# A decoder layer with routed experts: order of work at the start and at the end of the expert stage

## The diff under test

- The Silu table is loaded on ScalarE in the cross stage, ahead of the last tile's `st_e`, no longer behind the last `norm3`.
- The result of cross tile 6 is added to its input on VectorE (`x2_add`, no identity product on TensorE), not copied on ScalarE; its sums come ahead of `slots_first`.
- ScalarE copies all three strips of the first expert tile, VectorE none; ScalarE takes `mx_a(1)` ahead of the second tile's offsets. VectorE makes `token_at` ahead of its register loads and strips.
- TensorE multiplies out the unit ends behind `build(1, 2)` and three filler products, ahead of the third build; one more filler stands behind the last `st_f`. `find_first(1, 3)` comes ahead of the expert tiles.
- At the end `mx_c(8)` comes ahead of `mx_d(7)`, and VectorE copies the last strip of the last tile's down weights behind the sum of tile 7.

```diff
+WARM_UNITS = 3
-ADDED = range(2, 5)
+ADDED = (2, 3, 4, 6)
...
-            return 2 if n < BUILT else 0
+            return (3, 2)[n] if n < BUILT else 0
...
-                if t == ADDED.stop:
+                if t - 1 in ADDED:
                     act.wait_ge(s["x2_ready"], t)
...
+                    if (step, fn) == (NT + 2, x2_copy):
+                        nc.scalar.activation(warm_act[:], warm[:, 0:1], ACT.Silu)
...
-            nc.scalar.activation(warm_act[:], warm[:, 0:1], ACT.Silu)
             act.wait_ge(s["experts_in"], 32)
             act.wait_ge(s["experts_known"], 1)
-            act_offs = [strip_offsets(act, 0, 1, STRIPS - 1)]
+            act_offs = [strip_offsets(act, 0, 1, STRIPS)]
...
-            copy_gate_up(0, 1)
-            copy_gate_up(0, 2)
+            for j in range(1, STRIPS):
+                copy_gate_up(0, j)
             mx_a(0)
+            mx_a(1)
             act_offs.append(strip_offsets(act, 1, 1, STRIPS - 1))
-            mx_a(1)
...
+                    if step == NT + 2 and fn in (x2_add, ln3_sums, ln3_stats):
+                        continue
...
                 if step == TA + 4:
+                    x2_add(NT - 2)
+                    ln3_sums(NT - 2)
+                    ln3_stats(NT - 2)
                     slots_first()
...
-            for n in range(BUILT):
-                dve_offs[n] = strip_offsets(dve, n, STRIPS - 1, STRIPS)
-            copy_gate_up(0)
             at_places(TA, NT)
             dve.wait_ge(s["tokens_mm"], 1)
             v.tensor_copy(token_at[:], bank(0)[:, 0:NS]).then_inc(s["token_at_ready"], 1)
+            for n in range(BUILT):
+                dve_offs[n] = strip_offsets(dve, n, STRIPS - 1, STRIPS)
             copy_gate_up(1)
...
-                    copy_last_down(n, 2, STRIPS)
+                    copy_last_down(n, 2, 3)
...
+            copy_last_down(NS - 1, 3, STRIPS)
...
+                    if (step, fn) == (NT + 3, st_f):
+                        filler(1, 3)
...
-            build(1, 3)
+            build(1, 2)
+            filler(WARM_UNITS, 3)
             pe.wait_ge(s["ends_counted"], 1)
             mm(bank(4)[0:1, 0:NS * STRIPS], ends_past[:], ident[:, 0:NS * STRIPS]).then_inc(s["units_mm"], 1)
-            build(3, NT)
+            build(2, NT)
             find_first(0, 1)
             tokens(0, TA)
             tokens(TA, NT)
+            find_first(1, 3)
             filler(WARM_LAST, 3)
...
             mx_b(0)
-            find_first(1, 3)
             mx_b(1)
...
-                if n == NS - 1:
-                    mx_d(n - 2)
                 if n >= 3:
                     mx_c(n - 1)
                 if n == 2:
                     mx_d(1)
-                elif 4 <= n < NS - 1:
+                elif n >= 4:
                     mx_d(n - 2)
```

More of the change, by code:

```diff
@@ L1658, in mx_b @@
                 pe.wait_ge(s["gate_up_act"], sum(gate_up_on_act(k) for k in range(n + 1)))
-                pe.wait_ge(s["gate_up_copied"], sum(STRIPS - 1 - gate_up_on_act(k) for k in range(n + 1)))
+                if n >= 1:
+                    pe.wait_ge(s["gate_up_copied"], sum(STRIPS - 1 - gate_up_on_act(k) for k in range(n + 1)))
                 for start, base, name, free in ((0, 1, "gate_mm", "silu_done"), (I, 3, "up_mm", "hidden_ready")):
```

## The computation

```python
x = x + attn(layernorm(x), W_attn, b_attn, W_proj, b_proj)
x = x + xattn(layernorm(x), ctx, Wq, Wk, Wv, Wo, bo)
h = layernorm(x)
expert = argmax(h @ router_w.T)                 # one of 8 per token
for e in range(8):
    g, u = h @ gate_w[e].T, h @ up_w[e].T       # 352 wide
    y[expert == e] = (silu(g) * u) @ down_w[e].T
x = x + y
```

## Where the time went without the edit

| | |
|---|---|
| median of 3 runs | 178.13 us (178.12 to 179.08) |
| the profiled execution | 178.0 us, span 176.3 us |
| busy in the span | TensorE 157.8, VectorE 133.6, ScalarE 110.1, GpSimd 90.6 us |
| mean granted TensorE clock | 0.979 |
| last chain by engine | TensorE 73%, VectorE 10%, issue 5%, ScalarE 4%, GpSimd 3% |

### Its profile

One profiled execution on the slowest core, in us unless ns is written; L12 is line 12 of the kernel. 1 busy time (PEld: TensorE's weight loads), 2 busy tenths in 40 slices (PEclk: granted clock), 3 DMA queues, 4 the chain that ended last, 5 costly groups with the idle time before them and its releaser, 6 DMA issues.

```text
span 176.3 us, 4438 instructions
## 1 busy us (share of the span) xinstructions
PE 157.8 (89%) x1432; PEld 87.2 (49%) x1434; DVE 133.6 (76%) x531; ACT 110.1 (62%) x218; POOL 90.6 (51%) x186
## 2 busy tenths in 40 slices
PE   6699798999999999999989889899988878999950
PEld 2275376633353544444452437677884635456530
DVE  1866589898989889898827549979878667999820
ACT  3163666295849495867686744366769775887620
POOL 7275052755354444444447522578845047777642
PEclk9999999999999999999999999999998899999995
DMA  4998472620414232300000059911101113331100
GB/s 121 254 282 281 113 191 83 217 56 18 124 47 96 55 81 65 75 2 2 6 2 0 4 176 408 379 50 65 61 30 33 60 30 93 91 103 41 45 22 13
DMA packets 12627, 17.06 MB, mean 97 GB/s; under 512 B 1858, under 2 KB 9924, under 8 KB 12604
## 3 DMA queue, kind: packets, MB, share of 16 engines
q1 hardware_dynamic: 11404, 14.82, 28.1%
q0 software_dynamic: 800, 1.84, 3.5%
q10 hardware_dynamic: 400, 0.12, 0.4%
HBM read 12.97 MB, written 3.80 MB: 95 GB/s over the span
## 4 chain that ended last, share of the span: by engine, by line
PE 73%; DVE 10%; issue 5%; ACT 4%; POOL 3%; DMA 2%; DVEq 1%; ACTq 0%; POOLq 0%
PE ps L1212 62%; DVE scored L840 4%; PE ps L1382 3%; PE ps L1541 2%; DMA x_sb<-in_x 2%; ACT probs L492 1%; POOL xp L733 1%; PE ps L1651 1%; PE ps L1340 1%; PE ps L1674 1%; PE ps L1224 1%; ACT xp_t L399 1%; ACT xn_t L399 1%; PE ps L1676 1%; PE ps L1437 1%
## 5 line engine op out<-in xcount | busy, mean ns | idle before, releaser
L840 DVE CUSTOM_DVE_ANT_0 scored<-ps,late_keys 128x512 bf16<-128x512 f32 (+3 forms) x128 | 55.4, 487 | 4.5 <-PE ps L1212 3.7
L492 ACT ACTIVATE probs<-ps 128x1024 f32<-128x1024 f32 (+3 forms) x64 | 42.2, 707 | 18.2 <-PE ps L1212 17.8
L1212 PE MATMUL ps<-qk_sb 72*128 72x384 bf16 (+7 forms) x256 | 46.9, 301 | 1.9 <-ACT probs L492 0.7
L713 POOL TENSOR_SCALAR_AFFINE_SELECT probs<-probs 128x256 f32<-128x256 f32 x64 | 25.8, 409 | 33.7 <-ACT probs L492 32.9
L1212 PEld LDWEIGHTS ps<-qk_sb 74*128 74x128 bf16 (+1 forms) x256 | 19.8, 98 | 25.1 <-ACT probs L492 8.5
L1212 PE MATMUL ps<-probs,vg 128*32 128x512 f32 (+3 forms) x256 | 23.9, 444 | 0.7 <-ACT o_sb L399 0.5
L749 POOL DMA_INDIRECT probs<-rows_dram,token_at x10 | 11.2, 1116 | 10.3 <-DVE token_at L1188 7.5
L1178 DVE COPY qk_sb<-qk_sb 128x704 f32 x26 | 13.2, 555 | 2.0 <-issue 1.9
L1212 PE MATMUL ps<-qk_sb,routed_t 128*32 128x352 f32 (+1 forms) x160 | 13.6, 460 | 0.4 <-ACT routed_t L399 0.2
L755 POOL DMA_INDIRECT out<-probs,token_at x10 | 10.7, 1075 | 5.7 <-DVE probs L1157 3.6
L733 POOL TENSOR_TENSOR xp<-xe,xs_sum 128x512 f32<-128x512 f32 (+1 forms) x8 | 8.2, 1024 | 7.7 <-DVE xs_sum L965 7.6
(11 more groups left out here) (192 smaller groups left out, 290.0 us busy)
## 6 DMA issues: line engine op xcount, KB each, us to landing
qk_sb<-in_gate_up SPq DMA_DIRECT2D x1, 2816.0 KB, 10.3
qk_sb<-q_parts_dram SPq DMA_DIRECT2D x21, 96.0 KB
qk_sb<-k_parts_dram SPq DMA_DIRECT2D x21, 96.0 KB
qk_sb<-in_down SPq DMA_DIRECT2D x1, 1536.0 KB, 13.7
k_parts_dram<-part SPq DMA_DIRECT2D x4, 256.0 KB, 2.6
rows_dram<-row SPq DMA_DIRECT2D x8, 128.0 KB
q_parts_dram<-part SPq DMA_DIRECT2D x6, 128.0 KB, 2.5
x_sb<-in_x SPq DMA_DIRECT2D x2, 256.0 KB, 4.6
```

Source lines behind the costliest of these rows:

```text
L492: nc.scalar.activation(probs[:, kt, 2 * pair:2 * pair + 2, kt * P:T], ps[:, bk:bk + 2, kt * P:T], ACT.Exp, scale=float(DH) ** -0.5).then_i ...
L713: nc.gpsimd.affine_select(out=blk, in_=blk, compare_op=ALU.is_ge, fill=0.0, base=0, pattern=[[0, 2], [1, P]], channel_multiplier=-1)\
L840: read = v.tensor_tensor_reduce(out=scored[:, u % 3, keys], in0=bank(unit_bank(i, u))[:, keys], in1=late_keys[:, T - w:T], scale=1.0, scal ...
L1212: return nc.tensor.matmul(o, lhs, rhs, start=start, stop=stop)
```

## Timing with the edit

Change in run time: -0.66%.

The changed kernel took 176.94 us (median of 20 executions, 176.45 to 179.0), the kernel before 178.23 us (20 executions, 177.26 to 180.41): ratio 0.9934, interval 0.9911 to 0.9958, a gain of 1.2 us by the ratio and 1.3 us by the medians. The profiled execution of the changed kernel was one of its longest, 178.56 us, with a span of 176.7 us, longer than the 176.3 us profiled before.

A forecast was written before the change was run, and what follows sets the result against it. No single engine was taken as the limit at the hand-over and last three tiles: TensorE, ScalarE and VectorE wait for one another; between, TensorE is nearly full. 178.13 - 0.6 (head) - 0.6 (tail) = 176.9 us, range 175.9 to 178.2.

The forecast's parts named there:

- The end: Last tiles: transposing ahead of a down product hides a 0.72 us wait for ScalarE's copy; 0.6 us gained.
- The start: Hand-over from cross to expert stage: first expert product 0.3 to 0.9 us earlier, partly given back; about 0.6 us stays.
- The table load: Silu table load (1.28 us) moved into a 0.66 us ScalarE pause: last cross tile about 0.4 us later, strip copies freed.
- The unit ends: Counted ahead of the third build: some 0.7 us wait leaves the path, fillers return most; experts known perhaps 0.3 us earlier.
- The fillers: Filler products on TensorE around the builds: if they also hold the clock, the builds gain up to another 0.5 us.
- The way to the other side: Clock low through fillers, delayed last tile, VectorE's later loads and ScalarE's third strip eat the tail's gain: 178.3 us.

## Looking back

### Why the prediction was right, and which of its steps were not

The prediction was 176.9 us: 0.6 us gained where the cross stage hands over to the expert stage, and 0.6 us at the end. Measured were 176.94 against 178.23 us, ratio 0.9934. The end came as forecast and for the reason given. The start is shown to give 0.3 us, half of what was forecast, and by another path than the one named first; that the sum came out so exactly is in part luck. Times inside a trace are counted here from the start of the last cross tile's exponential, just ahead of the changed code.

**Main cause.** Two waits went away. At the end, transposing the hidden rows of tile 8 ahead of the down products of tile 7 hides TensorE's wait of 0.72 us for ScalarE: from the last Silu to the end of the span it is 9.70 to 9.79 us in the six traces that have the new order and 10.35 and 10.39 us in the two that have the old one, 0.6 us. At the start, VectorE's register loads (0.9 us) and its strip (0.5 us) no longer stand ahead of the last tokens' places, for which TensorE waited 0.88 us. With the split and order of the strip copies put back the first gate product starts 1.2 us later, the first Silu 0.85 us later, and the kernel took 178.69 us. Of those 0.85 us, 0.55 are register loads on TensorE that the change moved too and that cost on the old order; with these back in their old place as well the start is 0.3 us later at the first Silu. That run's time, 177.46 us on another chip, doesn't confirm the 0.3 us: its ratio to the kernel before is 0.9934, the changed kernel's own. The 0.3 us rest on the traces, and on executions whose clock shows no long fall: the changed kernel with the old end took 177.49 us there, the kernel before 177.78 us (5 and 19 executions).

**The end: right.** Predicted 0.6 us by the hidden wait, measured 0.63 us when the end alone was put back in the changed kernel.

**The start: too large, and partly for a wrong reason.** Predicted were a first gate product 0.3 to 0.9 us earlier, part of it given back by the second tile's strips, and 0.6 us kept. In the two traces it starts 1.24 us earlier, 0.35 us are given back to ScalarE's strips for the second tile, and 0.80 us reach the last Silu. But the trace before had TensorE at half clock in the builds and the one after did not. At full clock the order is worth 0.3 us; a fall of the clock in the builds is seen to cost the new start 0.83 us in an execution with the same code. The two traces alone would have put all 0.80 us on the order.

**The table load: wrong.** Its move was said to make the last cross tile 0.4 us later and, with earlier unit ends, to let ScalarE copy strips 0.8 us earlier. Put back alone, it changed nothing: 176.90 us, strips at 11.74 us against 11.73, the last normalizations from 9.17 us on in both. What the strips wait for is the list of experts and then ScalarE's own register loads; 0.9 us lay between list and strips in the trace before, with two registers, and 1.42 us after the change, with three. These loads go on while the engine is still loading its table. The error was to read the row ahead of the copies on the same engine as what holds them; the row of the copies said 0.34 us of "issue" ahead of them, and that was the sign. The Trainium skill, in "ScalarE: Activation LUTs", section "What ACT_TABLE_LOAD costs", gives about 1283 ns for the load and about 1380 ns of draining on top; this trace agrees on the load (1.28 us), and shows no drain, as the trial activation starts 0.02 us behind it.

**The unit ends: wrong in an execution whose clock holds.** Counting them ahead of the third build was to bring the list of experts 0.3 us earlier, by taking a wait of some 0.7 us out of its path. The list came 0.62 us earlier in the trace (10.31 against 10.93 us), but not because of their place: with the order put back and the fillers taken out, and the clock full, it came 0.1 us later than in the changed kernel, the strips at the same time, and the kernel took 176.97 us. From the sum of the ends to their product it was 0.74 us in the trace before, where the third build between them took 1.22 us at half clock, and 0.25 us at full clock with the same order, where the build took 0.70 us.

**The fillers.** That they would hold the clock, for up to another 0.5 us, is not shown: the clock fell in the builds in spite of them in the profiled execution with the old end, and held without them in the one with the unit ends put back.

**The way to the other side** was that the clock stays low through the fillers and the start gains nothing. It did happen in one profiled execution, the one of the changed kernel with its old end: there the first Silu came as late as before (16.29 against 16.35 us). How often it happens isn't known; the changed kernel's median shows that it isn't the rule.

**Left open.** The medians' 1.3 us is more than the 0.6 + 0.3 of the traces. The rest would fit falls of the clock that were rarer in the executions of the changed kernel: a mean clock under 0.985 stands beside 5 of its 20, beside 14 of 35 of the kernel before on one chip and 15 of 23 on another. No run shows that the change makes them rarer. Two medians don't fit the traces: the old kernel with the new end alone showed no gain (178.65 beside 178.72 us), and the changed kernel with its strip copies put back took 178.69 us, where its trace would give about 177.8.

### What to carry to other kernels

Before a busy instruction is priced as a delay of the next one on its engine, look at what the next one's row says it waited for: if it is "issue", the engine may be at its own register loads, and taking the instruction away can bring only idle time (here 1.69 us of it in place of the table load). When a kernel's time depends on where the clock falls, lay the traces on a common event just ahead of the changed code and compare distances, and look at the clock of that stretch in both; spans and even medians of a dozen executions hide an effect of half a per cent. Work that waits for the other engine's last result belongs behind work that is ready: here one swap of two groups of instructions at the end gave 0.6 us.

### What the runs showed of the hardware

- Ahead of TensorE's last products the granted clock fell to 0.5 for 3.4 us or longer in six of the eight profiled executions: in the builds (kernel before; changed kernel with the end put back; kernel before with the new end), in the attention stage (changed; strip copies put back) and near the start (strip copies and TensorE's loads put back); not with the table load or the unit ends put back. In the changed kernel's trace the four us ahead of the fall had TensorE busy for 3.20 of 4.00 us at full clock. The clock fell over the same code in one execution and not in another.
- The fillers don't prevent a fall: with them the clock was 0.69 in the builds of one execution. Longer ones were seen only without them: of the executions with a recorded clock, 16 of 82 without the fillers ahead of the unit ends had a mean clock under 0.978 over the whole span, and none of 68 with them. These 82 include 70 of the old kernel and of the old kernel with the new end, which differ in more than the fillers, so this is a hint and no more.
- Register loads of strip offsets from SBUF are not cheap on the path: two took 0.9 us on VectorE ahead of its strip, and 0.9 to 1.4 us passed on ScalarE from the list of experts to the first strip. They run while ScalarE loads its Silu table: with the load right ahead of the strips these started at 11.74 us, without it at 11.73.
